# The sixth group of the second product as seven quarter products

### What is the reference?

```python
next_h = jnp.tanh(xw_t + prev_h @ Wh)        # 2048 steps
...
def quant_linear(x, w, b):
    xq, s_in = quant_act_uint8(x)            # one scale for the whole tensor
    wq, s_w = quant_weight_int8_perchannel(w)
    bq = quant_bias_int32(b, s_in, s_w)
    return jnp.einsum('btd,fd->btf', xq, wq) + bq
h = jax.nn.relu(quant_linear(x, w1, b1))
return quant_linear(h, w2, b2)
...
x = x + ffn(rnn(x, cond_1024, Wx, Wh, b), w1, b1, w2, b2)
```

### What was edited?

The group at place 5, group 6 in the numbering of h, is made by quarters too, so that places 4, 5 and 6 are groups by quarters in a row, in banks 0 to 2, 4 to 6 and 0 to 2. This group is one of the fetched ones: its quarters land in four places that lie apart, so its conversion in place leaves gaps (the `STRIDED` case), and its four sums use the room of a group that is finished. The third fetched group's first two quarters go elsewhere and wait for another event. ScalarE converts the first half of group 6 ahead of `scale_output(2)`, the scaling of the last output tile of the plain group at place 3. VectorE places the four sums of the next group between the takes of the current one. The diff is cut to its core.

```diff
 SECOND_UNCHECKED = 2
 ORDER = (LAST, 3, 0, 5, 1, 6, 2, 7)
-BY_QUARTERS = (2, 4, 6)
-PLAIN = (0, 1, 3, 5, 7)
+BY_QUARTERS = (2, 4, 5, 6)
+PLAIN = (0, 1, 3, 7)
 HALF_F = FT // 2
-CHAIN_BANK, PLAIN_BANK, OTHER_BANK = 0, 1, 2
+QUARTER_BANKS = ((0, 1, 2), (0, 1, 2), (4, 5, 6), (0, 1, 2))
+STRIDED = 6
+BORROWED = 0
+assert ORDER[BY_QUARTERS[2]] == STRIDED and ORDER[BY_QUARTERS[0]] == BORROWED
 TAKEN = 5
 FIRST_BANK = (0, 1, 2, 3, 0, 1, 6, 4, 5, 2, 3, 0, 1, 6, 4, 5)
...
         places = ([quarter_words, 2 * quarter_words]
                   + [keep_at + 3 * keep_words + n * quarter_words for n in range(QUARTERS)]
-                  + [keep_at + n * quarter_words for n in range(QUARTERS)]
+                  + [keep_at + n * quarter_words for n in range(2)]
+                  + [quarter_words, 2 * quarter_words]
                   + [keep_at + keep_words + n * quarter_words for n in range(2)])
...
+        def strided_at(f):
+            return places[SPILLED.index(STRIDED) * QUARTERS + f // QUARTERS] + f % QUARTERS * GTOK
+        assert strided_at(QUARTERS) == strided_at(0) + quarter_words
+        assert strided_at(3 * QUARTERS) == strided_at(2 * QUARTERS) + quarter_words
         def whole_ints(g, pair):
-            return part(keep_at + g * keep_words + pair * GTOK, GTOK, U16).rearrange(
-                "p (e t) -> p e t", e=2)
+            at = strided_at(2 * pair) if g == STRIDED else keep_at + g * keep_words + pair * GTOK
+            return part(at, GTOK, U16).rearrange("p (e t) -> p e t", e=2)
         def whole_part(g, c, t):
+            if g == STRIDED:
+                half = part(strided_at(c * HALF_F), HALF_F * GTOK, F16)
+                half = half.rearrange("p (a z) -> p a z", a=HALF_F // 2)[:, :, 0:2 * GTOK]
+                return half.rearrange("p a (e t u) -> p a e t u", e=2, t=2)[:, :, :, t, :]
             half = part(keep_at + g * keep_words + c * HALF_F * GTOK // 2, HALF_F * GTOK // 2, F16)
-            return half.rearrange("p (f t u) -> p f t u", f=HALF_F, t=2)[:, :, t, :]
+            return half.rearrange("p (a e t u) -> p a e t u", e=2, t=2, u=HALF)[:, :, :, t, :]
         def whole_sum(g, m):
-            at = keep_at + g * keep_words + keep_words // 2 + (m - 1) * HALF_F * HALF // 2
-            return part(at, HALF_F * HALF // 2, F16).rearrange("p (f u) -> p f u", f=HALF_F)
+            home = BORROWED if g == STRIDED else g
+            at = keep_at + home * keep_words + keep_words // 2 + (m - 1) * HALF_F * HALF // 2
+            return part(at, HALF_F * HALF // 2, F16).rearrange("p (a e u) -> p a e u", e=2, u=HALF)
...
                 elif k < 2 + QUARTERS:
                     sp.wait_ge(relu_ready, 2 * (PAIRS - len(OWN)))
                     sp.wait_ge(own_ready, 2 * len(OWN))
+                elif k < 2 * QUARTERS:
+                    sp.wait_ge(quarter_made, 7)
+                elif k < 2 + 2 * QUARTERS:
+                    sp.wait_ge(relu_ready, 2 * (PAIRS - len(OWN)) + 2)
+                    sp.wait_ge(own_ready, 2 * len(OWN) + 2)
                 else:
-                    sp.wait_ge(quarter_made, 7 if k < 2 + 2 * QUARTERS else 14)
+                    sp.wait_ge(quarter_made, 14)
                 sp.wait_ge(spilled[n], 16 * SPILL)
...
                         if f == 0:
-                            if g > 0:
+                            if g == len(PLAIN) - 1:
+                                pe.wait_ge(y_ready, Y_RING + (BY_QUARTERS[2] + 1) * KT)
+                            elif g > 0:
                                 pe.wait_ge(y_ready, Y_RING + PLAIN[g - 1] * KT + d + 1)
...
-                if i > 0:
-                    pe.wait_ge(y_ready, Y_RING + (BY_QUARTERS[i - 1] + 1) * KT)
-                quarter_product(CHAIN_BANK, w2_part(0, 0), whole_part(g, 0, 0), first=True)
-                quarter_product(PLAIN_BANK, w2_part(1, 0), whole_part(g, 1, 0), first=True)
+                chain_at, plain_at, other_at = QUARTER_BANKS[i]
+                if i == 1:
+                    pe.wait_ge(y_ready, Y_RING + (BY_QUARTERS[0] + 1) * KT)
+                elif i == 2:
+                    pe.wait_ge(y_ready, Y_RING + (PLAIN[2] + 1) * KT)
+                elif i == 3:
+                    pe.wait_ge(y_ready, Y_RING + (BY_QUARTERS[1] + 1) * KT)
+                quarter_product(chain_at, w2_part(0, 0), whole_part(g, 0, 0), first=True)
+                quarter_product(plain_at, w2_part(1, 0), whole_part(g, 1, 0), first=True)
                 pe.wait_ge(w2_sums, 2)
                 pe.wait_ge(whole_sums, 4 * i + 3)
                 pe.wait_ge(quarter_taken, TAKEN * i + 1)
-                quarter_product(CHAIN_BANK, w2_sum(1), whole_sum(g, 2))
-                quarter_product(OTHER_BANK, w2_sum(0), whole_sum(g, 1), first=True)
+                quarter_product(chain_at, w2_sum(1), whole_sum(g, 2))
+                quarter_product(other_at, w2_sum(0), whole_sum(g, 1), first=True)
                 pe.wait_ge(w2_sums, 4)
                 pe.wait_ge(quarter_taken, TAKEN * i + 3)
-                quarter_product(CHAIN_BANK, w2_sum(2), whole_sum(g, 3))
+                quarter_product(chain_at, w2_sum(2), whole_sum(g, 3))
                 pe.wait_ge(quarter_taken, TAKEN * i + 4)
-                quarter_product(OTHER_BANK, w2_sum(3), whole_part(g, 1, 1))
+                quarter_product(other_at, w2_sum(3), whole_part(g, 1, 1))
                 pe.wait_ge(whole_sums, 4 * i + 4)
                 pe.wait_ge(quarter_taken, TAKEN * i + 5)
-                quarter_product(CHAIN_BANK, w2_part(1, 1), whole_sum(g, 4))
+                quarter_product(chain_at, w2_part(1, 1), whole_sum(g, 4))
...
-                    nc.scalar.activation(whole_ints(g, pair), keep[:, g, 2 * pair:2 * pair + 2, :],
+                    if g in SPILLED:
+                        act.wait_ge(fetched[2 * pair // QUARTERS], (SPILLED.index(g) + 1) * 16)
+                    nc.scalar.activation(whole_ints(g, pair), hidden_source(g, 2 * pair),
                                          ACT.Relu, scale=s_hid_inv[:, 0:1]).then_inc(whole_made, 1)
...
-            for i in range(len(BY_QUARTERS)):
-                ring_pair(i + 2, 2)
-                scale_output(i + 1)
-                ring_pair(i + 2, 6)
-                if i + 1 < len(BY_QUARTERS):
-                    whole_pairs(i + 1, 0, PAIRS)
-                ring_pair(i + 2, 10)
-                ring_pair(i + 2, 14)
+            ring_pair(2, 2)
+            scale_output(1)
+            ring_pair(2, 6)
+            whole_pairs(1, 0, PAIRS)
+            ring_pair(2, 10)
+            ring_pair(2, 14)
+            whole_pairs(2, 0, PAIRS // 2)
+            scale_output(2)
+            whole_pairs(2, PAIRS // 2, PAIRS)
+            whole_pairs(3, 0, PAIRS)
+            for f in (2, 6, 10, 14):
+                ring_pair(3, f)
...
+            def hidden_sum(i, m):
                 g = ORDER[BY_QUARTERS[i]]
-                dve.wait_ge(whole_made, (i + 1) * PAIRS)
-                difference(g, 1, whole_part(g, 0, 1), whole_part(g, 0, 0))
-                difference(g, 3, whole_part(g, 1, 1), whole_part(g, 0, 1))
-            def second_sums(i):
-                g = ORDER[BY_QUARTERS[i]]
-                dve.wait_ge(whole_sums, 4 * i + 1)
-                difference(g, 2, whole_part(g, 1, 1), whole_sum(g, 1))
-                dve.wait_ge(whole_sums, 4 * i + 3)
-                difference(g, 4, whole_part(g, 1, 0), whole_sum(g, 2))
+                if m == 1:
+                    dve.wait_ge(whole_made, i * PAIRS + PAIRS // (2 if g == STRIDED else 1))
+                    difference(g, 1, whole_part(g, 0, 1), whole_part(g, 0, 0))
+                elif m == 3:
+                    dve.wait_ge(whole_made, (i + 1) * PAIRS)
+                    difference(g, 3, whole_part(g, 1, 1), whole_part(g, 0, 1))
+                elif m == 2:
+                    dve.wait_ge(whole_sums, 4 * i + 1)
+                    difference(g, 2, whole_part(g, 1, 1), whole_sum(g, 1))
+                else:
+                    dve.wait_ge(whole_sums, 4 * i + 3)
+                    difference(g, 4, whole_part(g, 1, 0), whole_sum(g, 2))
...
+            for m in (1, 3, 2, 4):
+                hidden_sum(0, m)
+            def take_chain(i, made, r, t, done=quarter_taken):
+                take(i, made, r, t, QUARTER_BANKS[i][0], done)
+            def take_plain(i):
+                take(i, 2, 0, 0, QUARTER_BANKS[i][1], quarter_taken)
+            def take_other(i, made, r, t, done=quarter_taken):
+                take(i, made, r, t, QUARTER_BANKS[i][2], done)
+            output(1, range(KT))
+            take_chain(0, 1, 0, 0)
+            take_plain(0)
+            ring_pair(2, OWN[0])
+            take_chain(0, 3, 0, 1)
+            take_other(0, 4, 1, 1)
+            ring_pair(2, OWN[1])
+            take_chain(0, 5, 1, 1)
+            take_other(0, 6, 0, 1, y_ready)
+            take_chain(0, 7, 1, 0, y_ready)
+            ring_pair(2, OWN[2])
+            hidden_sum(1, 1)
+            hidden_sum(1, 3)
```

(43 more changed lines are left out.)

### Where does the old version spend its time?

One profiled execution on the slowest core, in us unless ns is written; L12 is line 12 of the kernel. 1 busy time (PEld: TensorE's weight loads), 2 busy tenths in 40 slices (PEclk: granted clock), 3 DMA queues, 4 the chain that ended last, 5 costly groups with the idle time before them and its releaser, 6 DMA issues.

```text
span 479.4 us, 8744 instructions
## 1 busy us (share of the span) xinstructions
PE 469.6 (98%) x3144; PEld 339.2 (71%) x3144; DVE 322.2 (67%) x525; ACT 246.7 (51%) x461; POOL 97.6 (20%) x69
## 2 busy tenths in 40 slices
PE   8999999999999999999989999999998999999997
PEld 3588888888999999999965444444443448576663
DVE  2789965468444545545588899988778797657643
ACT  0326455454333323323379788888885857355300
POOL 2833380310000000000000000000000875246523
PEclk9999999999999999999999999999999999999999
DMA  8983622100359000000000077720002567899874
GB/s 292 387 291 135 216 91 87 66 24 1 66 102 179 3 1 0 0 0 0 1 1 1 26 316 293 320 101 1 0 0 95 212 223 234 337 346 302 298 250 165
DMA packets 38174, 65.50 MB, mean 137 GB/s; under 512 B 19056, under 2 KB 19200, under 8 KB 34560
## 3 DMA queue, kind: packets, MB, share of 16 engines
q1 hardware_dynamic: 37472, 64.04, 38.8%
q10 hardware_dynamic: 576, 1.05, 0.6%
q0 software_dynamic: 96, 0.01, 0.0%
HBM read 39.93 MB, written 20.97 MB: 127 GB/s over the span
## 4 chain that ended last, share of the span: by engine, by line
PE 94%; DVE 3%; ACT 2%; DMA 1%; issue 1%; DVEq 0%; ACTq 0%
PE bank L882 21%; PE bank L679 18%; PE bank L1017 14%; PE bank L716 12%; PE bank L722 12%; PE bank L1067 8%; PE bank L706 3%; PE bank L764 3%; PE bank L742 1%; DMA arena<-x_t 1%; ACT arena L1250 1%; DVE slot_max L1626 1%; DVE arena L1620 1%; ACT arena L1256 0%; DVE arena L1880 0%
## 5 line engine op out<-in xcount | busy, mean ns | idle before, releaser
L655 POOL TENSOR_SCALAR arena<-arena,bq 128x512 f32<-128x512 f32 x32 | 56.8, 1790 | 317.1 <-DVEq L1957 275.5
L882 PE MATMUL bank<-arena,w_words 128*128 128x512 f16 (+1 forms) x512 | 112.3, 379 | 0.0
L1256 ACT ACTIVATE arena<-bank,bq,s_bits 128x512 f32<-128x512 f32 (+1 forms) x126 | 90.1, 766 | 21.3 <-PE bank L882 15.6
L882 PEld LDWEIGHTS bank<-arena,w_words 128*128 128x128 f16 x512 | 49.6, 98 | 57.9 <-issue 0.3
L1838 DVE TENSOR_REDUCE hid_parts<-arena 128x1 f32<-128x1024 f32 x60 | 70.6, 1214 | 12.6 <-ACT arena L1256 12.3
L1017 PE MATMUL bank<-arena,w2t 128*128 128x512 f16 x320 | 69.8, 379 | 0.6 <-DVE arena L1903 0.6
L716 PE MATMUL bank<-arena 128*128 x512 | 63.5, 277 | 0.0
L722 PE MATMUL bank<-arena 128*128 x512 | 62.4, 275 | 0.0
L716 PEld LDWEIGHTS bank<-arena 128*128 128x128 f32 x512 | 59.7, 192 | 0.6 <-issue 0.4
L722 PEld LDWEIGHTS bank<-arena 128*128 128x128 f32 x512 | 59.7, 192 | 0.0
L1017 PEld LDWEIGHTS bank<-arena,w2t 128*128 128x128 f16 x320 | 31.1, 98 | 38.1 <-issue 1.0
(11 more groups left out here) (120 smaller groups left out, 492.0 us busy)
## 6 DMA issues: line engine op xcount, KB each, us to landing
spill<-arena SPq DMA_DIRECT2D x12, 1024.0 KB, 3.9
arena<-spill SPq DMA_DIRECT2D x12, 1024.0 KB, 8.9
arena<-w SPq DMA_DIRECT2D x8, 1024.0 KB, 5.1
arena<-x_t SPq DMA_DIRECT2D x32, 256.0 KB, 3.5
y_t<-arena SPq DMA_DIRECT2D x32, 256.0 KB, 6.0
arena<-x_t SPq DMA_DIRECT2D x7, 1024.0 KB, 9.2
arena<-x_t ACTq DMA_DIRECT2D x4, 256.0 KB, 5.7
arena<-wx SPq DMA_DIRECT2D x4, 256.0 KB, 5.1
```

The costliest lines, as they stand in the source:

```text
L655: nc.gpsimd.tensor_scalar(xb(n)[:, d], xb(n)[:, d], bq2[:, d:d + 1], None, ALU.add).then_inc(xb_ready, 1)
L882: return nc.tensor.matmul(bank[:, at, :], w1t[:, k, f * P:(f + 1) * P], states_in[:, k, :], start=(k == 0), stop=(k == KT - 1))
L1256: return nc.scalar.activation(out[:, cols], bank[:, at, cols], ACT.Identity, bias=bq1[:, f:f + 1], scale=s1_bits[:, f:f + 1])
```

### How long did it take before?

| what | value |
|---|---|
| median of 3 runs | 480.84 us |
| span of the profiled execution | 479.4 us |
| TensorE matmuls busy | 469.6 us, 98% of the span |
| VectorE, ScalarE, GpSimd busy | 322.2, 246.7, 97.6 us |
| chain that ended last, by engine | PE 94%, DVE 3%, ACT 2%, DMA 1% |
| of it, plain second product (L1017) | 14% |
| of it, quarter products (L1067) | 8% |
| granted TensorE clock | full in all 40 slices |

### Faster or slower?

The edit cost 0.72% of the run time.

| | kernel before | changed kernel |
|---|---|---|
| median of 19 runs each | 481.64 us | 485.66 us |
| lowest to highest | 480.73 to 484.69 us | 481.83 to 486.76 us |
| ratio, 95% interval | | 1.0072 [1.0056, 1.0087] |
| span of the profiled execution | 479.4 us | 484.5 us |

The kernel became slower, by 0.72% [0.56%, 0.87%]; on the first median of 480.84 us that is 484.3 us, inside the forecast range of 482.1 to 485.2 us. The two medians of 19 runs differ by more, 4.02 us, and the changed kernel's own median, 485.66 us, stands 0.5 us above that range. The forecast of 483.3 us was too low. The profiled execution took 486.32 us, so it is one of the longer ones of this kernel.

A forecast was written before the change was run, and what follows sets the result against it. The prediction took TensorE to bound the kernel from 380 us to the end; -1.58 us gain and +3.8 us stall gave +2.2 us, with perhaps 0.3 us for input tiles: 483.3 us, range 482.1 to 485.2.

The forecast's parts named there:

- The gain of a group by quarters: Sixth group, on TensorE's path: 12.23 us by quarter products instead of 13.81 us plain, worth 1.58 us.
- The late quarter holds the scaling: On ScalarE, pairs three and four wait until 426.5 us and end at 428.8 us; the scaling ends at 429.5 us.
- TensorE stands for about 3.8 us: Fifth group's third product, due at 427.3 us, waits for VectorE's first take until 431.1 us: about 3.8 us.
- VectorE has room for seven takes and four sums more: VectorE gets seven takes and four sums more, for which it was said to have room; no time was added.
- Nothing behind gives that back: After TensorE's stall in the fifth group, nothing later recovers the about 3.8 us; sum with the gain +2.2 us.
- The input tiles of the seventh group: Seventh group's input tiles, just in time before, are wanted 1.6 us sooner, adding perhaps 0.3 us on average.
- The strongest other side: Fetched quarter lands some 4 us sooner, scaling isn't held up, 1.58 us come through: 479.3 us; chance of faster 0.09.

### Why was the prediction right in direction and too small in size?

The main cause, outright: the change put four conversions of a fetched group on ScalarE ahead of the scaling of the fourth group's last output tile, and two of them wait for a quarter that lands only near 426.4 us. That scaling frees the way for VectorE to take the fifth group's first quarter product out of its bank, and TensorE needs the bank. In the profiled execution TensorE then stood for 3.66 us at the third product of the fifth group, against a gain of 1.59 us, and ran at half clock behind it, which cost 2.81 us more. In the kernel before, with nothing changed but one such conversion swapped ahead of the scaling, the time was 484.26 us (ratio 1.0067 [1.0044, 1.0091]), with no gain to set against the loss; the whole change has 1.0072. In the changed kernel with the scaling put back first it was 482.11 us (1.0013).

- **The gain of a group by quarters, 1.58 us: right.** Each of the three in a row takes 12.2 us apart from the stall, where a plain one took 13.8 us.
- **The late quarter holds the scaling, 428.8 us for the end of the conversions: right.** They ended at 428.6 us, and the scaling started at 428.63 us, 4.8 us later than before. With that quarter fetched one group sooner, and ScalarE's order kept, this gap was gone. The Trainium skill, Perfetto Trace Analysis, section "Tensor Engine Instruction (MATMUL, LD_WEIGHTS)", says that ScalarE and VectorE execute strictly first in, first out. The trace agrees: the input of the scaling was complete near 423.9 us, yet it ran only behind the waiting conversions.
- **TensorE stands for about 3.8 us: right for the profiled execution.** The third product came 3.83 us late.
- **VectorE has room for seven takes and four sums more: only on average.** In the changed kernel its work made no gap of TensorE; from 440 to 460 us it was busy for 16.84 of 20 us. But its sums stand ahead of takes, and once the scaling was out of the way this order made gaps (see the last point).
- **"Nothing behind gives that back", and nothing adds to it: here the sum failed.** A term was missing, the clock. It fell from full to 0.50, the 1.2 GHz level, while TensorE stood, and 64 matmuls took 9.96 instead of 7.15 us. With 15 spare matmuls in the gap the late start was the same and the 64 took 7.15 us; that kernel took 483.46 us, 2.2 us less. So -1.58 + 3.83 + 2.81 = +5.06 us, against 484.5 - 479.4 = 5.1 us between the profiled spans, where the forecast had +2.2, or +2.5 with the term for the input tiles. The Trainium skill, TensorE: Matmul & The Clock Gate, section "Wait — 56ns, not 53.3ns?", gives a start-to-start time of N / 1.2 GHz while cold; as an estimate that is 213 ns for 256 columns. The trace agrees: behind the stall the first 24 matmuls took 5.28 us, 220 ns each, and at full clock 64 took 7.15 us, 112 ns each.
- **The penalty isn't paid in each execution, and the forecast lies between two kinds.** Of the changed kernel's 19 executions five took 481.83 to 483.04 us at a mean clock of 0.999, fourteen 483.67 to 486.76 us at 0.992 to 0.996. The forecast of 483.3 us lies where none was. That 484.3 us by the ratio, which takes in both kinds, stayed in the range is in part luck. Only one of the slower kind was profiled; how long TensorE stood in the five is open. With the full stall and a full clock they would have come near 481.64 - 1.58 + 3.83 = 483.9 us, so a shorter stall, by a sooner landing, would fit their times; no run shows it.
- **The input tiles of the seventh group, 0.3 us: not paid in this kernel.** Its last three groups ran without a gap, probably since the stall had given the loads time. Once the fifth group ran without a gap the wait appeared, at 1.16 us.
- **The strongest other side, 479.3 us if the scaling isn't held up: wrong.** With the late quarter fetched one group sooner, which brings that case about, the scaling was on time and the kernel took 481.99 us, not 479.3. With the scaling put back first it was 482.11 us. Each time the wait moved to VectorE, whose sums stood ahead of takes: gaps of 2.18 us in the one and of 1.03, 1.20 and 0.41 us in the other. With the scaling first and the sums behind the takes too, the time was that of before, 1.0002 [0.9989, 1.0014], with gaps of 1.15 and 1.16 us further on. Where the 1.59 us go even then was read from one trace only: the second gap hangs on store and load of the tiles, and the first on a VectorE that had waited 1.06 us for conversions and then was busy without a pause. No run here took these transfers or that load away, so their shares are not shown.

### What carries over to other kernels?

Before an operation that waits for a transfer is put into an engine's queue, look at what stands behind it there and which engine waits for that: an engine with half its time free can still hold up the busiest one. Read the landing time of that transfer from the trace of before (here the wait for it ended at 426.5 us, and the scaling behind it ran at 423.85), and count a stall of TensorE of some microseconds at more than its length, since the matmuls behind it may run at half clock. A wait that is taken out of one queue is worth its length only if the same late data isn't awaited in the next one. And what is moved behind the urgent operation starts later itself: the conversions put behind the scaling began at 424.07 us instead of 418.12, and VectorE's sums waited for them.

### What did the runs show of the hardware that was not expected?

The granted clock was at 0.9 or more in each slice of the changed kernel's profile up to the stall of 3.66 us of TensorE. It fell to 0.50 at 430.0 us, within the stall, and stayed there until past 436 us, which cost 2.81 us more, three quarters of the stall itself. In the profiled executions gaps of 0.41, 1.03, 1.20, 1.15 and 1.16 us left the clock at 1.00, and so did one of 1.99 us in the kernel before with the order swapped, though three others of its ten executions had a mean clock of 0.993 to 0.996. A gap of 2.18 us, in the kernel with the sooner fetch, was followed by matmuls at half clock and cost 6.97 - 5.40 = 1.57 us; among that kernel's ten executions the mean clock was 0.993 to 1.000. The same program can thus pay for the clock in one execution and not in the next.
